# Row maxima, one group to a slot over eleven of the attention phase's twelve slots, with the context's split in the twelfth

## The chip, the cores and the metric

One core of a Trainium2 chip runs the whole program. The metric is the device time of one execution in microseconds (us); lower is better.

## What is computed

A decoder layer for 32 sequences ("batches") of 112 tokens of 256 numbers, with three parts, each followed by a residual sum and a layer norm: a gated linear attention, a cross-attention on a context of 375 rows of 128 numbers (16 heads of 16 numbers), and a feed-forward part. The change touches only the second:

```
qh = (q @ Wq + bq) in 16 heads;  kh, vh = (ctx @ Wk + bk), (ctx @ Wv + bv) in 16 heads
scores = einsum('bhqd,bhkd->bhqk', qh, kh) / 4
attn = softmax(scores);  out = attn @ vh;  x = layernorm(x + concat(out) @ Wo + bo)
```

## The kernel before, in words

`attention_phase` (L785) is a software pipeline over the 32 batches. One **step** of it belongs to batch b and has twelve **slots** (SLOTS, 0 to 11). Each engine runs its own copy of the loop, in program order, and the engines meet only at semaphores. Steps come in four forms (two parities, two buffers), so a Fori loop holds four of them (`steps`, L90) and the first and last ones are written out.

In slot s of step b TensorE first computes a quarter of the heads against a third of the context, transposed ("scores", four matmuls, L1006), and ScalarE takes the exponential of them into a ring of six tiles (L1122). In slots 1, 4, 7 and 10 TensorE multiplies three such tiles with V ("weighing", `weigh`, L962, L971). The exponential needs the row's maximum subtracted. It comes in by the matmul itself: row 126 of QS holds the negated maxima, against a row of ones in KS. So the maxima of a batch must be known before its step begins, and their scores are computed once more for them, untransposed, ahead of time:

- The 16 heads form eleven **groups** (HEADS, L802), g0 to g10, of two heads or one: g0, g2, g4, g6 and g8 have two, the others one.
- MAXIMA (L804) says in which slot which groups are treated, and for which batch: `(2, ...)` for batch b+2, `(1, ...)` for batch b+1. Before: slot 9 g0; slot 10 g1 and g2; slot 11 g3 (all for b+2); slots 0 to 4 g4 to g8, one each; slot 5 g9 and g10 (for b+1). Slots 6, 7 and 8 have none.
- TensorE: `row_scores(0)` (L1009) treats the slot's first group right behind the slot's scores, `row_scores(1)` (L1020) the second, behind the weighing. One matmul a head (L993). The even groups write two PSUM banks, the odd ones a third (`bank_of`, L857), so group g waits until group g-2 has been reduced (L990). g0 also waits until the stack of its batch (K and Q rows, in KS and QS) has landed and until the transposed maxima of the batch before have left the bank that they share (`mT_sb`, L988 and L989).
- VectorE: one reduction for each group (L1088), in the slot of the group.
- In slot 7 TensorE transposes the sixteen maxima of batch b+1 (L1019, after all eleven reductions) and then multiplies the attention's output of batch b-1 with Wo (L1041). ScalarE copies the transposed maxima to mT (L1148) in slot 8, and SyncE writes them into row 126 of QS by a DMA (L887). The scores of slot 0 of the next step wait for that DMA (L1000).

Around them, in VectorE's order of a step: slot 1 the high part of the context b+4 (L1065, a cast), slot 3 a shuffle for the softmax's sums (L1074), slot 4 the low part of the context (L1069), slot 6 the product aN (L1078, after ScalarE's rz, L1135), slot 8 the residual sum r and its statistics (L1093 to L1098), slot 11 x2 (L1105). The two parts of the context feed the keys of b+4 in slots 8 and 10 (k0 and k1, L938) and, a step later, the values in slots 2, 4 and 6. GpSimd splits the keys in three, SyncE writes them to DRAM (L905) and reads them back as a stack, six DMAs (`load_stack`, L869 to L878). SyncE works in program order too: k_parts (L905), then a wait for the context's low part and the next load of the raw context ctxr (L908 to L910), then the row of maxima (L887), then q_parts in every second step, then the stack.

A slot's groups inside TensorE's loop:

```
row_scores(0)
if slot % CHUNKS == 1: ... weigh(...)
if there(b + 1, B) and slot == 7: wait(max_done of all groups); transpose
row_scores(1)
if slot in work: project(...)      # k in 8, 10; v in 2, 4, 6; q in 5
```

Of the kernel before, what the change touches and what calls it, by code (L numbers as in the profile page):

```python
# [13 lines left out]
B, S, E = 32, 112, 256  # L14
# [58 lines left out]
def after(eng, sem, value):  # L73

    if not isinstance(value, int) or value > 0:
        eng.wait_ge(sem, value)


def apart(eng, m):


    eng.sem_inc(m.passed, 1)


def there(g, n):

    return not isinstance(g, int) or 0 <= g < n


def steps(eng, first, lo, hi, last, step):  # L90

    for g in range(first, lo):
        step(g, g // 2, g % 2)
    with eng.Fori(0, (hi - lo) // 2) as i:
        for k in range(2):
            step(i * 2 + (lo + k), i + lo // 2, k)
    for g in range(hi, last):
        step(g, g // 2, g % 2)
# [22 lines left out]
def high(eng, out, a):  # L121

    return eng.tensor_copy(out, a)  # L123
# [661 lines left out]
def attention_phase(nc, m, ctx, io):  # L785
    def sb(name, shape, dt=F32):
        return ctx.enter_context(nc.sbuf_tensor(name, shape, dt))
# [13 lines left out]
    RING = 6  # L801
    HEADS = [(0, 2), (2, 1), (3, 2), (5, 1), (6, 2), (8, 1), (9, 2), (11, 1), (12, 2), (14, 1), (15, 1)]  # L802
    GROUPS_OF = len(HEADS)
    MAXIMA = {9: (2, (0,)), 10: (2, (1, 2)), 11: (2, (3,)), 0: (1, (4,)), 1: (1, (5,)), 2: (1, (6,)), 3: (1, (7,)), 4: (1, (8,)), 5: (1, (9, 10))}  # L804
    PT = [sb(f"PT{k}", [128, W]) for k in range(RING)]
    nm = sb("nm", [S, NH], BF16)
    ones = sb("ones", [NH, SC], BF16)
# [39 lines left out]
    def maxima(b, j, slot, k):  # L847


        if slot not in MAXIMA:  # L850
            return B, None, None, ()
        ahead, groups = MAXIMA[slot]
        if ahead == 1:
            return b + 1, 1 - j, k if j == 0 else 1 - k, groups
        return b + 2, j, 1 - k, groups

    def bank_of(g, i):  # L857

        return 2 if g % 2 and g < GROUPS_OF - 1 else i

    with nc.Block() as block:
# [183 lines left out]
        @block.vector  # L1045
        def _(dve):
            dve.memset(QS[0][1][:, :, :], 0.0)
            dve.memset(KS[0][1][:, :, :], 0.0).then_inc(s["ones_done"], 1)
            dve.memset(ones[:, :], 1.0).then_inc(s["ones_done"], 1)
            dve.memset(pv_bank[:, :], 0.0)  # L1050
            dve.tensor_copy(idb[:, :], m.ident[:, :])
            for k in range(2):
                for j in range(2):
                    for c in range(CHUNKS):
                        dve.tensor_copy(V[k][:, j, c, :, DK:DK + 1], vmask[:, c:c + 1].to_broadcast([128, NH, 1]))

            def step(p, half, k):
                for j in range(2):
                    b = p * 2 + j
                    for slot in range(SLOTS):  # L1060
                        if slot == 1 and there(b + 4, B):
                            dve.wait_ge(s["ctx_in"], (b + 5) * 16)
                            after(dve, s["v_ps"], (b + 3) * CHUNKS)
                            apart(dve, m)
                            high(dve, ctxp[j][0][:, :], ctxr[:, :]).then_inc(s["ctx_high"], 1)  # L1065
                        if slot == 4 and there(b + 4, B):
                            dve.wait_ge(s["ctx_high"], b + 5)
                            apart(dve, m)
                            dve.tensor_tensor(ctxp[j][1][:, :], ctxr[:, :], ctxp[j][0][:, :], ALU.subtract).then_inc(s["ctx_low"], 1)  # L1069
                        if there(b - 1, B) and slot == 3:  # L1070
                            dve.wait_ge(s["aT_done"], b)
                            after(dve, s["lz_done"], b - 1)
                            apart(dve, m)
                            dve.stream_shuffle(zb[:, :], aT[:, :], [DK] * 32).then_inc(s["zb_done"], 1)  # L1074
                        if there(b - 1, B) and slot == 6:
                            dve.wait_ge(s["rz_done"], b)
                            after(dve, s["wo_ps"], b - 1)
                            dve.tensor_tensor(aN[:, :], aT[:, :], rz[:, :], ALU.mult).then_inc(s["aN_done"], 1)  # L1078
                        a, _, _, groups = maxima(b, j, slot, k)
                        if there(a, B):  # L1080

                            for g in groups:
                                first, n = HEADS[g]
                                dve.wait_ge(s["max_ps"], a * GROUPS_OF + g + 1)
                                if g == 0:
                                    after(dve, s["mT_ps"], a)
                                src = mx_pair if n == 2 else mx_bank[bank_of(g, 0)][0:S, 0:SC]
                                dve.tensor_reduce(nm[:, first:first + n], src, AX.X, ALU.max, negate=True).then_inc(s["max_done"], 1)  # L1088
                        if there(b - 1, B):
                            if slot == 8:  # L1090

                                dve.wait_ge(s["wo_ps"], b)
                                dve.tensor_tensor(r2[:, :], misc[0:S, 0:E], m.xres[:, bass.ds(b - 1, 1), :].rearrange("p a e -> p (a e)"), ALU.add).then_inc(s["r2_done"], 1)  # L1093
                                dve.wait_ge(s["r2_done"], b)
                                dve.bn_stats(st[:, :], r2[:, :]).then_inc(s["st_done"], 1)
                                dve.wait_ge(s["st_done"], b)
                                apart(dve, m)
                                dve.bn_aggr(mv[:, :], st[:, :]).then_inc(s["mv_done"], 1)  # L1098
                            if slot == 11:
                                dve.wait_ge(s["rstd_done"], b)  # L1100
                                after(dve, s["x2T_ps"], b - 2)
                                after(dve, s["x2_kept"], b - 2)
                                if there(b - 3, B):
                                    dve.wait_ge(lt_out[1 - j], ((b - 1) // 2 if isinstance(b, int) else p + j - 1) * 32)
                                dve.tensor_scalar(x2[1 - j][:, :], r2[:, :], mv[:, 0:1], rstd[:, 0:1], ALU.subtract, ALU.mult).then_inc(s["x2_done"], 1)  # L1105
            steps(dve, -1, 2, N - 4, N + 1, step)

        @block.scalar
        def _(act):
            act.preload_act_table_set(LOG_EXP)  # L1110

            def step(p, half, k):
                nk = 1 - k
                for j in range(2):
                    b = p * 2 + j
                    work = pieces(p, j)
                    for slot in range(SLOTS):
# [5 lines left out]
                        if there(b - 1, B):  # L1123
# [12 lines left out]
                            if slot == 10:  # L1136
# [2 lines left out]
                                act.wait_ge(s["lnv_done"], b)  # L1139
                                after(act, s["x2_done"], b - 1)  # L1140
                                act.activation(rstd[:, :], lnv[:, :], ACT.Exp, scale=-0.5).then_inc(s["rstd_done"], 1)
                        if there(b + 1, B) and slot == 8:

                            jj = 1 - j
                            act.wait_ge(s["mT_ps"], b + 2)
                            if there(b, B):
                                act.wait_ge(mrow_in[1 - jj], (p + 1) * 16)
                            act.activation(mT[:, :], mx_bank[0][0:NH, 0:S // 2].bitcast(BF16), ACT.Copy).then_inc(s["mT_sb"], 1)  # L1148
# [3 lines left out]
                        if slot - 1 in work:  # L1152
# [8 lines left out]
                            else:  # L1161
                                after(act, s["pv_ps"], (q - 3) * SLOTS)
                                act.activation(V[nk if j == 0 else k][:, 1 - j, i, :, 0:DK], pj[:, 0:E].rearrange("p (h d) -> p h d", h=NH), ACT.Identity, scale=vmask[:, i:i + 1]).then_inc(s["v_sb"], 1)
            steps(act, -1, 2, N - 4, N + 1, step)

        @block.gpsimd
# [477 lines left out]
```

## Time and profile before

| | us |
|---|---|
| median of 3 runs | 1103.59 |
| lowest, highest | 1099.37, 1103.65 |
| the profiled execution's own time | 1099.81 |
| its span | 1098.0 |
| TensorE busy (matmul) in the span | 933.6 (85%) |
| VectorE, ScalarE, GpSimd busy | 800.9, 578.1, 599.3 |

The span falls into three phases: the first runs to about 331 us, the attention phase from there to about 844 us, and the feed-forward part to the end. The busy time is of the whole span; a stage is read from its own stretch. A matmul's duration contains its passage through the array, and the next one starts before it ends, so that starts, not durations, show TensorE's pace.

### The profile page before, as it was taken

The page shows a single profiled execution, that of the slowest core. Times are in us where ns is not written, and L with a number is a line of the kernel's source. Part 1 is how long each engine was busy: PE and PEld are TensorE (multiplying, and loading weights), DVE is VectorE, ACT ScalarE, POOL GpSimd, SP SyncE. Part 2 cuts the span into 40 slices and gives each one's busy share as a digit, 9 for nine tenths or more (in the row PEclk, how much of TensorE's full clock was granted, in tenths as well). Part 3 has the DMA queues.
Part 4 walks back from the last instruction along what each step waited for, and adds up shares of the span by engine and source line. Part 5 has one row for each costly group of instructions (what it writes and reads, how often), then busy time and mean ns, then how long its engine had stood idle before and what let it go on. Part 6 is the DMA issues. An engine that isn't in the chain of part 4 may idle for free. (4 is left out here: it accounts for less than half of the span.)

```text
span 1098.0 us, 28115 instructions
## 1 busy us (share of the span) xinstructions
PE 933.6 (85%) x9336; PEld 768.3 (70%) x9336; DVE 800.9 (73%) x1526; ACT 578.1 (53%) x1188; POOL 599.3 (55%) x665
## 2 busy tenths in 40 slices
PE   3588888888663899999999999999884799999996
PEld 2577777778552677777777777777663588888886
DVE  3588888888747776677767777767663878888885
ACT  1566665755321566776666767666663223333332
POOL 4767668766657655556555566655301544333343
PEclk9699999999985999999999999999997799999998
DMA  4110101100134776676766676666521100000001
GB/s 130 34 27 18 34 17 33 33 17 17 35 86 121 174 178 151 170 177 154 177 161 157 164 178 164 162 164 168 140 49 54 47 5 22 22 21 20 19 19 34
DMA packets 84132, 97.54 MB, mean 89 GB/s; under 512 B 33074, under 2 KB 77172, under 8 KB 80884
## 3 DMA queue, kind: packets, MB, share of 16 engines
q1 hardware_dynamic: 84068, 96.73, 34.8%
q8 instruction: 36, 0.59, 0.2%
q14 instruction: 28, 0.23, 0.1%
HBM read 68.67 MB, written 27.87 MB: 88 GB/s over the span
## 5 line engine op out<-in xcount | busy, mean ns | idle before, releaser
L1122 ACT ACTIVATE PT<-bank 128x448 f32<-128x448 f32 x384 | 206.8, 550 | 142.1 <-PE bank L1006 138.8
L1088 DVE TENSOR_REDUCE nm<-bank 112x1 bf16<-112x375 f32 (+1 forms) x352 | 246.8, 723 | 33.4 <-PE bank L993 32.1
L993 PE MATMUL bank<-KS,QS 126*112 126x375 bf16 x512 | 148.2, 343 | 18.8 <-DVE nm L1088 11.0
L1006 PE MATMUL bank<-QS,KS 127*128 127x112 bf16 x1536 | 139.2, 213 | 7.0 <-DMA QS<-mT 4.5
L1518 POOL TENSOR_TENSOR hT<-h,hT 128x448 fp32r<-128x448 f32 x64 | 79.2, 1271 | 103.7 <-DVE hT L123 103.7
L123 POOL CAST kp<-kf 128x375 bf16<-128x375 f32 x64 | 45.7, 715 | 153.5 <-ACT kf L1157 139.4
L1006 PEld LDWEIGHTS bank<-QS,KS 127*128 127x128 bf16 x1536 | 98.1, 98 | 42.2 <-ACT PT L1122 8.4
L130 PEld LDWEIGHTS bank<-w,hT 128*112 128x112 f32 x768 | 92.0, 175 | 12.5 <-issue 6.0
L130 PE MATMUL bank<-w,hT 128*112 128x256 f32 x768 | 96.8, 281 | 3.3 <-POOL hT L1518 3.1
L971 PE MATMUL bank<-PT,V 128*17 128x112 f32 x3072 | 98.7, 261 | 0.3 <-ACT aT L1127 0.2
L130 PE MATMUL bank<-xp,w 128*128 128x448 f32 x384 | 92.3, 376 | 1.0 <-DVE w L1444 1.0
L1483 ACT ACTIVATE h<-bank,b 128x448 f32<-128x448 f32 x64 | 40.8, 637 | 99.1 <-PE bank L1353 96.7
L477 PE MATMUL bank<-qh,kh 128*112 128x112 f32 x640 | 75.8, 274 | 16.0 <-DVE aT L625 16.0
L993 PEld LDWEIGHTS bank<-KS,QS 126*112 126x112 bf16 x512 | 54.3, 131 | 48.1 <-DVE nm L1088 36.7
L1093 DVE TENSOR_TENSOR r<-bank,xres 112x256 f32<-112x256 f32 x32 | 13.6, 425 | 100.4 <-PE bank L1041 100.4
L477 PEld LDWEIGHTS bank<-qh,kh 128*112 128x112 f32 x640 | 70.8, 185 | 18.6 <-DVE aT L625 17.9
L971 PEld LDWEIGHTS bank<-PT,V 128*17 128x17 f32 x3072 | 66.0, 97 | 22.9 <-issue 14.3
L130 PEld LDWEIGHTS bank<-xp,w 128*128 128x128 f32 x384 | 74.0, 194 | 9.0 <-DVE w L1444 1.7
L130 PE MATMUL bank<-xp,w_inp 128*128 128x224 f32 x384 | 52.8, 298 | 31.0 <-POOL xp L733 31.0
L761 POOL TENSOR_TENSOR kh<-kk,dec 128x256 f32<-128x256 f32 (+1 forms) x64 | 44.6, 697 | 59.7 <-ACT dec L719 59.7
L130 PEld LDWEIGHTS bank<-xp,w_inp 128*128 128x128 f32 x384 | 49.9, 211 | 35.4 <-issue 20.5
L123 DVE CAST hT<-h 128x448 fp32r<-128x448 f32 x64 | 70.3, 1169 | 0.0
(180 smaller groups left out, 2084.2 us busy)
## 6 DMA issues: line engine op xcount, KB each, us to landing
k_parts<-kp SPq DMA_DIRECT2D x32, 562.5 KB, 4.9
KS<-k_parts SPq DMA_DIRECT2D x32, 562.5 KB, 5.4
KS<-k_parts SPq DMA_DIRECT2D x32, 375.0 KB, 6.1
ctxr<-in_ctxT SPq DMA_DIRECT2D x32, 187.5 KB, 4.5
KS<-k_parts SPq DMA_DIRECT2D x32, 187.5 KB, 6.2
q_parts<-qp SPq DMA_DIRECT2D x16, 336.0 KB, 3.6
QS<-q_parts SPq DMA_DIRECT2D x32, 168.0 KB, 5.7
xT<-in_xT SPq DMA_DIRECT2D x16, 224.0 KB, 2.9
```

The source lines that it names most:

```text
L123: return eng.tensor_copy(out, a)
L130: mm = pe.matmul(out, a[x], b[y], start=start and i == 0, stop=stop and i == 2)
L477: mm = pe.matmul(a_bank[(k * LEVELS + l) % 2][0:S, j * S:(j + 1) * S], kh[k][:, l, j, :], qh[k][:, l, j, :], start=True, stop=True)
L761: pool.tensor_tensor(blocks(kh[k][:, l], run), blocks(kk, run), blocks(dec[:, l], run), ALU.mult)
L971: mm = pe.matmul(pv_bank[32 * i:32 * i + VW, u * S:(u + 1) * S], V[k][:, j, c, u * 4 + i, :], PT[(j * SLOTS + slot) % RING][:, i * S:(i + ...
L993: mm = pe.matmul(mx_bank[bank_of(g, h - first)][0:S, 0:SC], QS[kk][jj][0:SHIFT_ROW, h, :], KS[kk][jj][0:SHIFT_ROW, h, :], start=True, stop ...
L1006: mm = pe.matmul(st_bank[slot % 2][:, i * S:(i + 1) * S], KS[k][j][:, u * 4 + i, CHUNK[c]:CHUNK[c] + 128], QS[k][j][:, u * 4 + i, :], star ...
L1088: dve.tensor_reduce(nm[:, first:first + n], src, AX.X, ALU.max, negate=True).then_inc(s["max_done"], 1)
L1093: dve.tensor_tensor(r2[:, :], misc[0:S, 0:E], m.xres[:, bass.ds(b - 1, 1), :].rearrange("p a e -> p (a e)"), ALU.add).then_inc(s["r2_done" ...
L1122: act.activation(PT[(j * SLOTS + slot) % RING][:, :], st_bank[slot % 2][:, 0:W], ACT.Exp).then_inc(s["pt_done"], 1)
L1483: act.activation(h[:, t, :], h_bank[t % len(h_bank)][:, 0:FT], ACT.Gelu, bias=b1[:, t:t + 1]).then_inc(s["gelu_done"], 1)
L1518: pool.tensor_tensor(hT[1][:, t, :], h[:, t, :], hT[0][:, t, :], ALU.subtract).then_inc(s["h_low"], 1)
```

## The change

MAXIMA gets one group in each of eleven slots: g0 to g3 in slots 8, 9, 10 and 11 (for b+2), g4 to g10 in slots 0 to 6 (for b+1). Slot 7 alone has none. Both parts of the context's split are now made in slot 7 of VectorE's order, one behind the other. ScalarE copies the transposed maxima in slot 7 in place of slot 8. The second call of `row_scores` finds no group any more.

```
-    MAXIMA = {9: (2, (0,)), 10: (2, (1, 2)), 11: (2, (3,)), 0: (1, (4,)), 1: (1, (5,)), 2: (1, (6,)), 3: (1, (7,)), 4: (1, (8,)), 5: (1, (9, 10))}
+    MAXIMA = {**{8 + g: (2, (g,)) for g in range(4)}, **{g - 4: (1, (g,)) for g in range(4, GROUPS_OF)}}
...
-                        if slot == 1 and there(b + 4, B):
+                        if slot == 7 and there(b + 4, B):
                             dve.wait_ge(s["ctx_in"], (b + 5) * 16)
                             after(dve, s["v_ps"], (b + 3) * CHUNKS)
                             apart(dve, m)
                             high(dve, ctxp[j][0][:, :], ctxr[:, :]).then_inc(s["ctx_high"], 1)
-                        if slot == 4 and there(b + 4, B):
                             dve.wait_ge(s["ctx_high"], b + 5)
                             apart(dve, m)
                             dve.tensor_tensor(ctxp[j][1][:, :], ctxr[:, :], ctxp[j][0][:, :], ALU.subtract).then_inc(s["ctx_low"], 1)
...
-                        if there(b + 1, B) and slot == 8:
+                        if there(b + 1, B) and slot == 7:
 
                             jj = 1 - j
                             act.wait_ge(s["mT_ps"], b + 2)
```

## Rows read from the trace of the kernel before

**Rows 1.** Busy time of each engine (instructions), clock, DMA share, GB/s in one step

```profile
514.84:529.68 14.84, 14.28 (x195) 10.82 (x192) 10.75 (x21) 10.41 (x26) 10.43 (x13) 1.00 0.62 156
```

**Rows 2.** Weight loads' waits over ten steps, 500 to 648.4 us: total, times, longest

```profile
PEld bank L993 <- DVE nm L1088: 10.0, 30, 0.5
```

**Rows 3.** TensorE's order of time in one step: start, duration, line, tiles, count

```profile
532.18 0.36 PE L1006 MATMUL bank<-QS,KS 127*128 127x112 bf16 x4
532.65 0.53 PE L993 MATMUL bank<-KS,QS 126*112 126x375 bf16 x2
...
534.47 0.33 PE L993 MATMUL bank<-KS,QS 126*112 126x375 bf16 x1
535.05 0.37 PE L993 MATMUL bank<-KS,QS 126*112 126x375 bf16 x1 [0.25 <-DVE nm L1088]
...
537.61 0.21 PE L1019 MATMUL bank<-idb,nm 112*16 112x112 bf16 x1
...
539.57 0.36 PE L1006 MATMUL bank<-QS,KS 127*128 127x112 bf16 x4
...
540.35 0.37 PE L1006 MATMUL bank<-QS,KS 127*128 127x112 bf16 x4
540.88 0.52 PE L993 MATMUL bank<-KS,QS 126*112 126x375 bf16 x2 [0.16 <-issue]
...
543.70 0.36 PE L1006 MATMUL bank<-QS,KS 127*128 127x112 bf16 x4
544.00 0.53 PE L993 MATMUL bank<-KS,QS 126*112 126x375 bf16 x2
```

**Rows 4.** VectorE's order of time in the same step

```profile
531.65 0.94 DVE L1088 TENSOR_REDUCE nm<-bank 112x2 bf16<-112x750 f32 x1 [0.16 <-PE bank L993]
...
533.60 0.55 DVE L1069 TENSOR_TENSOR ctxp<-ctxr,ctxp 128x376 fp32r<-128x376 f32 x1
534.07 1.93 DVE L1088 TENSOR_REDUCE nm<-bank 112x2 bf16<-112x750 f32 x3
535.92 0.68 DVE L1078 TENSOR_TENSOR aN<-aT,rz 128x448 f32<-128x448 f32 x1
539.88 0.42 DVE L1093 TENSOR_TENSOR r<-bank,xres 112x256 f32<-112x256 f32 x1 [3.29 <-PE bank L1041]
...
540.91 0.18 DVE L1098 BATCH_NORM_AGGREGATE mv_a<-st_a 112x2 f32<-112x6 f32 x1
541.44 1.40 DVE L1088 TENSOR_REDUCE nm<-bank 112x2 bf16<-112x750 f32 x2 [0.34 <-PE bank L993]
543.00 1.45 DVE L1088 TENSOR_REDUCE nm<-bank 112x2 bf16<-112x750 f32 x2 [0.16 <-PE bank L993]
```

**Rows 5.** ScalarE's order of time in the same step

```profile
535.11 0.57 ACT L1135 ACTIVATE rz<-lz 128x448 f32<-128x448 f32 x1
...
540.41 0.23 ACT L1148 ACTIVATE mT<-bank 16x112 bf16<-16x112 bf16 x1
```

**Rows 6.** SyncE's order of time: its DMAs of one step, and of the stack

```profile
520.92 0.41 SPq L905 DMA_DIRECT2D k_parts<-kp  x1
521.67 0.37 SPq L910 DMA_DIRECT2D ctxr<-in_ctxT  x1
525.91 0.58 SPq L887 DMA_DIRECT2D QS<-mT  x1
...
530.15 2.13 SPq L878 DMA_DIRECT2D QS<-q_parts  x3
```

**Rows 7.** DMA issues of 500 to 560 us: KB each, median us to landing

```profile
k_parts<-kp SPq DMA_DIRECT2D x4, 562.5 KB, 5.0
...
ctxr<-in_ctxT SPq DMA_DIRECT2D x4, 187.5 KB, 4.4
...
QS<-mT SPq DMA_DIRECT2D x4, 3.5 KB, 1.7
```

**Rows 8.** Page, costliest groups: the scores' row of the whole span

```profile
L1006 PE MATMUL bank<-QS,KS 127*128 127x112 bf16 x1536 | 139.2, 213 | 7.0 <-DMA QS<-mT 4.5 <-ACT PT L1122 1.8 <-DMA KS<-ones 0.7
```

More of the change, by code:

```diff
@@ L803, in attention_phase @@
     GROUPS_OF = len(HEADS)
-    MAXIMA = {9: (2, (0,)), 10: (2, (1, 2)), 11: (2, (3,)), 0: (1, (4,)), 1: (1, (5,)), 2: (1, (6,)), 3: (1, (7,)), 4: (1, (8,)), 5: (1, (9, 10))}
+    MAXIMA = {**{8 + g: (2, (g,)) for g in range(4)}, **{g - 4: (1, (g,)) for g in range(4, GROUPS_OF)}}
     PT = [sb(f"PT{k}", [128, W]) for k in range(RING)]
@@ L1060, in step @@
                     for slot in range(SLOTS):
-                        if slot == 1 and there(b + 4, B):
+                        if slot == 7 and there(b + 4, B):
                             dve.wait_ge(s["ctx_in"], (b + 5) * 16)
@@ L1065, in step @@
                             high(dve, ctxp[j][0][:, :], ctxr[:, :]).then_inc(s["ctx_high"], 1)
-                        if slot == 4 and there(b + 4, B):
                             dve.wait_ge(s["ctx_high"], b + 5)
@@ L1141, in step @@
                                 act.activation(rstd[:, :], lnv[:, :], ACT.Exp, scale=-0.5).then_inc(s["rstd_done"], 1)
-                        if there(b + 1, B) and slot == 8:
+                        if there(b + 1, B) and slot == 7:
                             jj = 1 - j
```

## The prediction

> **What bounds the kernel now.** I read the view by stretches first, for one step of the attention phase. In 14.84 us TensorE's matmuls are busy for 14.28, VectorE for 10.75, ScalarE for 10.41, at a granted clock of 1.00, its upper level (2.4 GHz) [rows 1]. The reader is to see that TensorE's program order sets the step, and that the other engines matter where TensorE waits for them. TensorE's weight loads are busy for 10.82 only [rows 1]. The view of waits then names the largest of their idle times: 10.0 us in ten steps for VectorE's maxima, three times a step [rows 2].
>
> The order of time shows where these are. I take starts, not busy time. Four matmuls of scores take 0.36 to 0.37 with the last one's 0.213 in it [rows 3, 8]: 0.052 from one start to the next, 0.21 for four. A head of the maxima takes 0.19 (0.52 less the last one's 0.33). Then TensorE stood still
>
> - in slot 4 for 532.65 - 532.18 - 0.21 = 0.26: g8 waits for the reduction of g6, which ends at 532.59 [rows 3, 4];
> - in slot 5 for 535.05 - 534.47 - 0.19 = 0.39: g10 waits for g8's reduction. Three reductions stand in a row from 534.07 (1.93), and g8's, the second, is done just before 535.05;
> - in slot 9 for 540.88 - 540.35 - 0.21 = 0.32: g0 waits for mT, which ScalarE copies from 540.41 to 540.64 [rows 5];
> - in slot 0 for 544.00 - 543.70 - 0.21 = 0.09: g4 waits for g2's reduction, which ends at 543.94.
>
> Together 1.06 us of 14.84. This is the most that the change can take from one step.
>
> Matmul busy time leaves 14.84 - 14.28 = 0.56 us a step as room, and the starts leave twice as much. The Trainium skill (Perfetto Trace Analysis, Identifying the Most-Contended Engine) says that matmul busy time is a poor measure of headroom and that the busy share of weight loads is to be taken. By the matmuls' busy share, the sum below would have to stay under 29 x 0.56 = 16 us; by the weight loads' (10.82 of 14.84) it could be over 100 us, though waits that the change doesn't touch are among these. The trace sides with the page in direction only, and I go by the starts.
>
> **The change, part by part.** No instruction is added or dropped: 16 heads, eleven reductions, two parts of the split, one copy, the same DMAs. Only places change. I count from the start of slot 8 (539.57 before).
>
> *g0 to g3, slots 8 to 11.* g0 stands at 0.21. Its reduction begins 0.56 after the matmul (540.88 to 541.44) and takes 0.94: done at 1.71. Slot 8 is 0.78 without g0, so slot 9 starts at 0.78 + 0.38 = 1.16, slot 10 at 1.16 + 0.40 = 1.56, and g2 could begin at 1.77, when g0 is reduced: no wait. But VectorE has r and its statistics behind g0 in slot 8. Before, this chain took 539.88 to 541.09 = 1.21 in an empty stretch. Now it ends at 1.71 + 1.21 = 2.92, g1 at 3.40 (0.48, from 1.40 less 0.94), g2 at 4.32. g4 may begin at 4.37. By its own work TensorE would have it at 4.13 - 0.32 + 0.21 = 4.02. **So the wait in slot 0 grows from 0.09 to 0.35, while that of slot 9 (0.32) goes.** Gain of this half: 0.06. What is late next here is the statistics' chain, and behind it rstd on ScalarE and x2 in slot 11, which have no one waiting before slot 1.
>
> *The copy of mT, slot 7.* g0 needs it a slot sooner. The transposition is at 537.61 and Wo's products keep TensorE until 539.57, so the copy (0.23) in slot 7 lies beside them: cost nothing. If that cover went, g0 would wait for it as in slot 9 now, 0.3. The v copy queued behind it on ScalarE comes 0.3 later; k0 needs that bank only in slot 8.
>
> *g4 to g8, slots 0 to 4.* Same work between g6 and g8: the wait of 0.26 stays.
>
> *g9 and g10, slots 5 and 6.* g10 is half a slot and the query's product away from g8: 0.39 goes, and g10's 0.19 is merely moved. The danger is the transposition in slot 7, which waits for g10's reduction, behind aN on VectorE. From the start of slot 5's scores (534.26): rz ends at 1.42 [rows 5], aN at 2.15 with 0.05 for the hand-over, g10's reduction (0.55) at 2.70, and the transposition stands at 3.35 - 0.39 = 2.96. Margin 0.21.
>
> *The split, slot 7.* 0.55 for the low part [rows 4] and no more than that for the high one; in slots 7 and 8 VectorE was empty for 3.29 [rows 4], so they cost nothing there, and k0 has Wo's 1.9 us of cover. Removed from slots 1 and 4, they shorten queues that nobody waited on, but for the trio: in slot 4 the low part stood just ahead of it.
>
> *Queues that the split is moved past.* SyncE waits for the low part before it issues ctxr, and ctxr stands ahead of the row of maxima. Before, ctxr went at 521.67, 0.75 behind k_parts, and the row at 525.91 [rows 6]. Now the low part is done about 1.3 us before slot 8, ctxr goes then, and the row behind it about 0.5 before slot 8, where it was 1.17 behind it. The row is thus 1.7 us sooner, but behind 187.5 KB of ctxr and the rest of k_parts. It landed in 1.7 [rows 7]; the bounds are -1.7 (nothing in the way) and + 2.7 (it takes ctxr's 4.4). I take half the gain. Scores waited 4.5 us in all for that row over the span [rows 8]; of that 2 go. The stack's last DMA (issued by 532.3) is followed by g0 at 540.88, some 4 us after a landing like ctxr's; a slot less and 0.45 less still leave over 2. A delay costs nothing up to there.
>
> *Ends of the phase.* In the first steps the stack of a batch is only just there, and g0 now stands ahead of k0. By slot 8's length, 0.8 each in two steps: 1.5 lost (between 0 and 3).
>
> **Sum.** 0.06 + 0.39 = 0.45 a step. Batches 1 to 29 have all groups: 29 x 0.45 = 13.0, plus 2, less 1.5: 13.5 us. The profiled execution's own time of 1099.8 becomes 1086.3. That execution stands 3.8 below the median (1103.59), so for the median I say 1090. Per-step bounds: 0.1 (the chain on VectorE runs longer when nothing lies between its parts, and the margin of 0.21 is used up) to 0.75 (the chain costs nothing in slot 0), so 3 to 23 us.
>
> **The rivals.**
>
> *A, forecast, 0.60:* as above, 1085 to 1097.
>
> *B, more is won, 0.11.* If r's chain overlaps with g1's reduction, or scores of slot 0 come late for another reason, the wait in slot 0 stays at 0.09. Then 0.71 a step, 21 us: 1082. Against it: VectorE works in order and each link of the chain waits for the one before.
>
> *C, the wait only moves, 0.20.* The transposition in slot 7 finds g10 unreduced. The margin of 0.21 falls if rz slips behind the v copy on ScalarE (0.47 in the order of time), and then 0.3 is lost there, and another 0.1 in slot 0. 0.05 a step is left, 1 to 2 us: 1102. For it: the margin is the smallest of all. Against: rz stands ahead of the v copy in the program.
>
> *D, slower, 0.09.* The row of maxima gets stuck behind ctxr. Place: SyncE's queue, then scores in slot 0, where all of TensorE waits. It is needed at 3.8 from slot 8's start and leaves at -0.5. Landing in 1.7 it has 2.6 to spare. It decides from a landing time of 4.3 on; with k_parts' 5.0 behind ctxr's 0.4 of issue, it would come about 1.0 late, 0.55 a step net of the gain of 0.45: 16 us slower than before, 1120. Against: k_parts has already run for some 3 us when the row goes.
>
> That the change doesn't do what it says is excluded by the table: every group keeps one slot, in order.
>
> **How the numbers follow.** About 0.5% (5.5 us) can be told from no change. A and B are faster (0.71 + 0.01 of C), C is mostly the same, D slower. The likeliest is A: 1090. The range leaves out D, C's upper end and B's lower half: 1080 to 1101.
>
> **What would show it.** Right: the step of 14.84 becomes 14.4; the single matmul of g10 has no idle time in front; slot 8 shows g0 right behind the scores; slot 0's distance from scores to g4 grows from 0.30 to about 0.55; r begins about 1.7 after slot 8 instead of 0.3; mT's copy lies under Wo's products. Wrong: idle time in front of the transposition (C), scores of slot 0 waiting for the row (D), or g4's distance still at 0.30 (B).

## The result and the profile after

The changed kernel takes 1089.18 us (median of 4 runs, 1085.06 to 1090.95) against 1103.62 for the kernel before on the same chip: ratio 0.987, 95% interval 0.984 to 0.990, faster by 1.3%. 1090 was forecast. The profiled execution's span is 1086.0 where it was 1098.0.

The view by stretches, one step of the changed kernel (columns as in [rows 1]):

```profile
514.41:528.82 14.41, 14.12 (x199) 10.69 (x194) 10.98 (x21) 10.52 (x26) 9.43 (x14) 1.00 0.59 157
```

The step went from 14.84 to 14.41, at the same granted clock of 1.00 (the upper level). The waits of the weight loads over ten steps, beside [rows 2]:

```profile
PEld bank L130 <- ACT V L1162: 4.6, 11, 0.4
...
PEld bank L993 <- DVE nm L1087: 2.7, 10, 0.3
```

VectorE's maxima are in this view once a step and no longer three times. But there is a wait that was not there before: a value product (L130) waits for ScalarE's eviction of V. TensorE's order of time shows where, beside [rows 3]:

```profile
520.22 0.36 PE L1006 MATMUL bank<-QS,KS 127*128 127x112 bf16 x4
520.42 0.49 PE L993 MATMUL bank<-KS,QS 126*112 126x375 bf16 x2
...
521.63 0.36 PE L1006 MATMUL bank<-QS,KS 127*128 127x112 bf16 x4
521.94 0.53 PE L993 MATMUL bank<-KS,QS 126*112 126x375 bf16 x2
...
524.09 0.36 PE L1006 MATMUL bank<-QS,KS 127*128 127x112 bf16 x4
524.38 0.53 PE L993 MATMUL bank<-KS,QS 126*112 126x375 bf16 x2
...
527.40 0.36 PE L1006 MATMUL bank<-QS,KS 127*128 127x112 bf16 x4
527.87 0.53 PE L993 MATMUL bank<-KS,QS 126*112 126x375 bf16 x2
...
530.62 0.36 PE L1006 MATMUL bank<-QS,KS 127*128 127x112 bf16 x4
530.82 0.33 PE L993 MATMUL bank<-KS,QS 126*112 126x375 bf16 x1
531.32 0.62 PE L130 MATMUL bank<-wvp,ctxp 128*128 128x256 f32 x3 [0.18 <-ACT V L1162]
```

With 0.21 for the scores and 0.19 for a head, as before: slot 8 has g0 right behind the scores, no wait (0.32 before, in slot 9); slot 10, where g2 waits for the reduction of g0, 521.94 - 521.63 - 0.21 = 0.10; slot 0, 0.08 (0.09 before); slot 4, 0.26 (unchanged); slot 6, behind g10, 531.32 - 530.82 - 0.19 = 0.31, new, where slot 5 had 0.39. Sum 0.75 for 1.06 before. The rest of the 0.43 saved is mostly in the query's product, which has 0.76 from its start to the next scores (529.86 to 530.62) and had 0.85 before (535.25 to 536.10). Why it is longer behind g10 was not tested.

VectorE and ScalarE around these two places, beside [rows 4, 5]:

```profile
520.94 0.94 DVE L1087 TENSOR_REDUCE nm<-bank 112x2 bf16<-112x750 f32 x1 [2.10 <-PE bank L993]
521.80 0.41 DVE L1092 TENSOR_TENSOR r<-bank,xres 112x256 f32<-112x256 f32 x1
...
522.93 1.91 DVE L1087 TENSOR_REDUCE nm<-bank 112x1 bf16<-112x375 f32 x3
...
530.94 0.62 DVE L1077 TENSOR_TENSOR aN<-aT,rz 128x448 f32<-128x448 f32 x1 [0.33 <-ACT rz L1134]
531.48 0.54 DVE L1087 TENSOR_REDUCE nm<-bank 112x1 bf16<-112x375 f32 x1
```

```profile
529.89 0.54 ACT L1121 ACTIVATE PT<-bank 128x448 f32<-128x448 f32 x1 [0.35 <-PE bank L1006]
530.34 0.57 ACT L1134 ACTIVATE rz<-lz 128x448 f32<-128x448 f32 x1
530.80 0.47 ACT L1162 ACTIVATE V<-bank,vmask 128x256 f32<-128x256 f32 x1
...
532.96 0.25 ACT L1147 ACTIVATE mT<-bank 16x112 bf16<-16x112 bf16 x1 [0.22 <-PE bank L1019]
```

r stands behind g0's reduction, as forecast, and the chain from r up to g1 lasts from 521.80 to 522.93. The eviction of V ends at 531.27, and the product that needs its bank starts at 531.32. The copy of mT lies under the product with Wo.

### The profile page after: what moved, and what is told of

It reads as the page before. It is cut to its first block and busy times, and to the rows that moved or that the text cites. A ratio compares the mean times of both kernels' runs of the same rounds, so it can differ in the third digit from the quotient of the medians.

```text
span 1086.0 us, 28115 instructions
## 1 busy us (share of the span) xinstructions
PE 933.0 (86%) x9336; PEld 768.4 (71%) x9336; DVE 803.0 (74%) x1526; ACT 582.0 (54%) x1188; POOL 572.3 (53%) x665
## 5 line engine op out<-in xcount | busy, mean ns | idle before, releaser
L123 POOL CAST kp<-kf 128x375 bf16<-128x375 f32 x64 | 31.8, 497 | 161.4 <-ACT kf L1156 147.0
L130 PEld LDWEIGHTS bank<-w,hT 128*112 128x112 f32 x768 | 92.1, 175 | 12.3 <-issue 6.0
L130 PE MATMUL bank<-w,hT 128*112 128x256 f32 x768 | 96.7, 282 | 3.3 <-POOL hT L1517 3.0
L130 PE MATMUL bank<-xp,w 128*128 128x448 f32 x384 | 92.5, 377 | 0.8 <-DVE w L1443 0.8
L130 PEld LDWEIGHTS bank<-xp,w 128*128 128x128 f32 x384 | 74.2, 195 | 8.7 <-DVE w L1443 1.4
L130 PE MATMUL bank<-xp,w_inp 128*128 128x224 f32 x384 | 53.8, 302 | 29.4 <-POOL xp L733 29.4
L130 PEld LDWEIGHTS bank<-xp,w_inp 128*128 128x128 f32 x384 | 50.9, 214 | 34.2 <-issue 20.5
L130 PE MATMUL bank<-wvp,ctxp 128*128 128x256 f32 x288 | 61.6, 323 | 12.7 <-ACT V L1162 7.1
L993 PEld LDWEIGHTS bank<-KS,QS 126*112 126x112 bf16 x512 | 54.5, 131 | 22.3 <-DVE nm L1087 14.4
```

What stands on the lines that cost most here:

```text
L130: mm = pe.matmul(out, a[x], b[y], start=start and i == 0, stop=stop and i == 2)
L993: mm = pe.matmul(mx_bank[bank_of(g, h - first)][0:S, 0:SC], QS[kk][jj][0:SHIFT_ROW, h, :], KS[kk][jj][0:SHIFT_ROW, h, :], start=True, stop ...
```

## The experiments

Each is compared with the kernel before on its own chip; between experiments the ratios are compared. The step is given beside them: the mean distance in the trace from one product with Wo to the next, over sixteen steps. It is 14.84 us in the kernel before and 14.42 in the changed one, and it is finer than the ratios, since it leaves out the other phases of the program.

### One part of the change at a time

`e1_split`: MAXIMA and the copy as before, the split in slot 7.

> Only the context's split is moved to slot 7; the groups of the maxima and the copy of mT stay as before. Theory W (each part of the change is worth the waits that it removes, and the spread of the groups is worth little by itself): the low part no longer stands ahead of the three reductions of slot 4, so g8 is reduced 0.45 us sooner and g10's wait in slot 5 (0.39) goes; but slot 6's value product then stands before ScalarE's eviction of the one before it, as in the changed kernel, and gives back some 0.3. Step 14.84 to 14.70, time 0 to 6 us less than before. Rival G (the spread of the groups is what pays): g10's wait stays, 0 to 1 us less.

`e2_copy`: only

```
-                        if there(b + 1, B) and slot == 8:
+                        if there(b + 1, B) and slot == 7:
```

> Only the copy of mT is moved from slot 8 to slot 7. Theory W: the wait of g0 in slot 9 (0.32 us a step) goes, and the row of maxima is written some 2 us sooner, so that no scores wait for it: step 14.84 to 14.5, 9 to 13 us less than before, nearly the whole gain of the change. Rival G: g0 was only let through sooner to meet the next wait (g2 in slot 10 behind the statistics on VectorE), 0 to 3 us less.

`e3_split_copy`: these two together, MAXIMA as before.

> The split and the copy in slot 7, but the groups as before, two to slots 5 and 10 and none to 6, 7 and 8. Theory W: both waits go, the one of slot 4 stays, the value product of slot 6 waits for ScalarE in any case: step 14.4, the time of the changed kernel within 2 us. Rival G: at least 5 us slower than the changed kernel.

`e4_groups`: only

```
-    MAXIMA = {9: (2, (0,)), 10: (2, (1, 2)), 11: (2, (3,)), 0: (1, (4,)), 1: (1, (5,)), 2: (1, (6,)), 3: (1, (7,)), 4: (1, (8,)), 5: (1, (9, 10))}
+    MAXIMA = {**{8 + g: (2, (g,)) for g in range(4)}, **{g - 4: (1, (g,)) for g in range(4, GROUPS_OF)}}
```

> Only the groups are spread, one to a slot; the split stays in slots 1 and 4 and the copy of mT in slot 8. Theory W: g0 in slot 8 now stands ahead of ScalarE's copy behind the exponential of slot 8, and waits some 1.0 us a step with k0 queued behind it, against 0.7 that is gained: 5 to 20 us slower than before. Rival G: faster than before by 5 us or more.

| | split in 7 | copy in 7 | groups spread | ratio to before, 95% interval | median us | step, us |
|---|---|---|---|---|---|---|
| e1_split | yes | | | 0.996, 0.994 to 0.998 | 1098.46 | 14.68 |
| e2_copy | | yes | | 0.989, 0.988 to 0.991 | 1090.15 | 14.55 |
| e3_split_copy | yes | yes | | 0.988, 0.985 to 0.991 | 1089.60 | 14.39 |
| e4_groups | | | yes | 1.020, 1.016 to 1.023 | 1124.01 | 15.57 |
| the change | yes | yes | yes | 0.987, 0.984 to 0.990 | 1089.18 | 14.42 |

Theory W holds in the first three; in e4 its direction holds and its size does not. **One number, the slot of a copy of 16 x 112 numbers, brings most of the change's gain**: 0.29 of 0.42 us a step. The ratios alone can't tell it from the whole. The split brings 0.16 by itself, and the two add up in e3. The spread of the groups, which gives the change its name, adds nothing measurable to split and copy; by itself it costs 2%. TensorE's order of time in e4_groups shows the price:

```profile
534.99 0.36 PE L1006 MATMUL bank<-QS,KS 127*128 127x112 bf16 x4
536.30 0.52 PE L993 MATMUL bank<-KS,QS 126*112 126x375 bf16 x2 [0.95 <-ACT mT L1148]
```

g0 waits 1.1 us in slot 8 (536.30 - 534.99 - 0.21), since the copy, left in slot 8, comes behind that slot's exponential. The earlier copy is thus what makes the earlier g0 possible, and worth having without it. The loss was expected at 5 to 20 us and is some 22, 0.73 a step: theory W counted all of g10's wait as gained, but in e4 too the value product of slot 6 then waits (531.66 - 531.16 - 0.19 = 0.31), where nothing of the split has moved:

```profile
531.16 0.33 PE L993 MATMUL bank<-KS,QS 126*112 126x375 bf16 x1
531.66 0.63 PE L130 MATMUL bank<-wvp,ctxp 128*128 128x256 f32 x3 [0.18 <-ACT V L1163]
```

In e2_copy the same view shows g0 in slot 9 with no wait:

```profile
538.52 0.37 PE L1006 MATMUL bank<-QS,KS 127*128 127x112 bf16 x4
538.73 0.49 PE L993 MATMUL bank<-KS,QS 126*112 126x375 bf16 x2
```

What scores wait for, over the whole span, in e1_split, where the copy is late:

```profile
  DMA QS<-mT: 8.9, 8
  ACT PT L1121: 8.4, 35
```

and in e2_copy, where that DMA is no longer among them:

```profile
  ACT PT L1122: 10.6, 39
  issue: 5.5, 35
```

In e1_split the split alone removes g10's wait, and the value product's wait takes its place, with the groups where they were. TensorE, slots 5 and 6:

```profile
521.39 0.53 PE L993 MATMUL bank<-KS,QS 126*112 126x375 bf16 x2
521.76 0.92 PE L941 MATMUL bank<-x1T,wq 128*128 x4
522.51 0.36 PE L1006 MATMUL bank<-QS,KS 127*128 127x112 bf16 x4
523.02 0.63 PE L130 MATMUL bank<-wvp,ctxp 128*128 128x256 f32 x3
```

g9 and g10 go through together; then the product stands 0.51 behind the scores' start, where 0.18 was enough before (536.10 to 536.28).

### The two waits that are left

`e5_evict_first`: on the changed kernel, in ScalarE's slot 5 the block of rz goes behind the evictions, and in VectorE's slot 6 the block of aN behind the reduction.

```
-                            if slot == 5:
-                                act.wait_ge(s["lz_done"], b)
...
+                        if there(b - 1, B) and slot == 5:
+                            act.wait_ge(s["lz_done"], b)
...
```

> The changed kernel, with ScalarE's eviction of the second value product ahead of rz in slot 5, and VectorE's reduction of g10 ahead of aN in slot 6. Theory V (slot 6's value product waits 0.33 us a step for that eviction, which stands behind the exponential and rz, and this ate most of what g10's spread had won): the wait goes, aN comes 0.5 later but still under the weighing and the transposition. Step 14.41 to 14.1, 8 to 10 us less than the changed kernel. Rival L (TensorE is so full that each wait removed comes back at the next one, or the wait is that of a bank and not of ScalarE's order): within 2 us of the changed kernel; or aN late stops the product with Wo by 0.3 and more.

`e6_g8_behind_weighing`: on the changed kernel, in slot 4 alone, `row_scores(0)` is called behind the weighing.

```
-                        row_scores(0)
+                        late = slot in (4,)
+                        if not late:
+                            row_scores(0)
...
-                        row_scores(1)
+                        if late:
+                            row_scores(0)
```

> The changed kernel, with g8 behind the weighing of slot 4 and not ahead of it. Theory V: g8's wait of 0.26 for g6's reduction has the weighing's 0.7 us in front and goes; g9 and g10 have slots of their own and don't wait for g8's later reduction. Step 14.41 to 14.15, 7 us less than the changed kernel. Rival L: the 0.26 comes back in slots 5 and 6, within 2 us of the changed kernel.

`e7_both`: both edits.

> Both edits together on the changed kernel. Theory V: the two waits are apart and add up, step 13.8 to 13.85, 15 to 18 us less than the changed kernel. Rival L: less than 60% of the sum of the two single ones.

`e8_both_old_groups`: both edits on e3_split_copy, so with the old MAXIMA.

> The same two edits on the kernel with the split and the copy in slot 7 but the groups as before, g9 and g10 both in slot 5. If the spread of the groups is of use only as room: g10, right behind g9, now waits some 0.3 us for the later reduction of g8, step 14.0 to 14.1, some 6 to 8 us slower than with the groups spread. If the spread is of no use at all: the same time as with the groups spread.

| | ratio to before, 95% interval | median us | over the changed kernel's 0.987 | step, us |
|---|---|---|---|---|
| e5_evict_first | 0.979, 0.977 to 0.981 | 1079.58 | -0.8% | 14.07 |
| e6_g8_behind_weighing | 0.975, 0.973 to 0.976 | 1076.72 | -1.2% | 14.10 |
| e7_both | 0.966, 0.965 to 0.968 | 1067.51 | -2.1% | 13.76 |
| e8_both_old_groups | 0.982, 0.981 to 0.984 | 1085.14 | -0.5% | 14.26 |

Theory V holds: each wait was real and they add up, by the ratios (0.8 and 1.2 against 2.1) and by the steps (0.35 and 0.32 against 0.66). e7_both is faster than both kernels. Slot 6 in e5_evict_first, where the product follows g10 at once:

```profile
515.01 0.33 PE L993 MATMUL bank<-KS,QS 126*112 126x375 bf16 x1
515.06 0.63 PE L130 MATMUL bank<-wvp,ctxp 128*128 128x256 f32 x3
515.53 0.37 PE L1006 MATMUL bank<-QS,KS 127*128 127x112 bf16 x4
```

From g10 to the next scores 0.52, 0.96 in the changed kernel (530.82 to 531.78). Some 0.13 of these 0.44 comes back one slot on, at the product with Wo. It now stands 0.28 behind the transposition, where it was 0.15 (532.67 to 532.82). In e7_both, with the same edit, aN ends at 512.12:

```profile
512.09 0.21 PE L1021 MATMUL bank<-idb,nm 112*16 112x112 bf16 x1
512.37 1.95 PE L1044 MATMUL bank<-wo,aN 128*112 128x256 f32 x8
```

This is rival L's late aN, smaller than the 0.3 that it asked for. Slot 4 in e7_both:

```profile
507.57 0.36 PE L1006 MATMUL bank<-QS,KS 127*128 127x112 bf16 x4
507.92 0.77 PE L971 MATMUL bank<-PT,V 128*17 128x112 f32 x24
508.62 0.53 PE L993 MATMUL bank<-KS,QS 126*112 126x375 bf16 x2
...
509.35 0.37 PE L1006 MATMUL bank<-QS,KS 127*128 127x112 bf16 x4
```

The slot takes 1.78 where it took 2.09 (527.40 to 529.49): 0.31 and not only the wait of 0.26. So e6 gave more than expected: 29 steps of 0.31 are 9 us, and the ratios say 13 with some 4 to either side. e7 gave more as well, 23 us by the ratios and 19 by its steps, for an expected 15 to 18.

e8 shows what the spread is good for. With g9 and g10 in one slot, TensorE waits in slot 5:

```profile
503.63 0.33 PE L993 MATMUL bank<-KS,QS 126*112 126x375 bf16 x1
504.26 0.37 PE L993 MATMUL bank<-KS,QS 126*112 126x375 bf16 x1 [0.30 <-DVE nm L1087]
```

0.63 - 0.19 = 0.44 for g8's reduction, which now comes later. The spread is room, worth nothing until something uses it, and then 1.6% (0.966 against 0.982). That is twice what was expected. A step of e8 is 0.50 longer than one of e7, where 0.3 had been expected; this wait is 0.44 of it, and the rest was not taken apart.

### Is the statistics' chain just hidden?

`e9_stats_twice`: on the changed kernel, one more `bn_stats` of r into a tile that nobody reads, between r and its statistics.

```
+                                dve.bn_stats(st_b[:, :], r2[:, :]).then_inc(s["stb_done"], 1)
                                 dve.bn_stats(st[:, :], r2[:, :]).then_inc(s["st_done"], 1)
```

> The changed kernel, with the statistics of r computed a second time into a tile that nobody reads, so that VectorE's chain between g0 and g1 is one link longer (0.43 us busy, 0.45 from start to start). Theory K (that chain is just hidden: g4 in slot 0 starts right behind g2's reduction, which stands behind the chain, so any more of it is paid in full): g4 starts 0.45 later after slot 8's start (4.16 to 4.6), step 14.41 to 14.85, 12 to 14 us slower than the changed kernel. Rival F (the chain has room, and slot 0's small wait is of another origin): step 14.41 to 14.5, 0 to 3 us slower.

Ratio 0.997 (0.994 to 1.000), median 1099.15: 1.0% slower than the changed kernel, some 11 us with 4 to either side (12 to 14 expected), for an instruction whose result nobody uses. Slot 8's start and slot 0 in its trace:

```profile
508.23 0.36 PE L1007 MATMUL bank<-QS,KS 127*128 127x112 bf16 x4
...
512.10 0.36 PE L1007 MATMUL bank<-QS,KS 127*128 127x112 bf16 x4
512.72 0.53 PE L994 MATMUL bank<-KS,QS 126*112 126x375 bf16 x2 [0.26 <-DVE nm L1088]
```

g4 starts 4.49 behind slot 8's start; in the changed kernel 524.38 - 520.22 = 4.16. The 0.33 between them is the link's length from start to start on VectorE (510.25 to 510.60, 0.35), where 0.45 was expected from the link before it. The step is 14.75, 0.33 longer as well. Theory K holds: g4 starts behind g2's reduction already in the changed kernel, with a wait below 0.1 us, and all that is added to the chain is paid.

## Why the prediction was right, and where it wasn't

The forecast was case A: a step of 14.4 and 1090 us. The step is 14.41 and the time 1089.18. But the two terms of a step were off by 0.21 and 0.23, one down and one up, and that they cancelled was luck.

**Slots 8 to 0: 0.06 forecast, 0.27 measured.** g4 was put at 4.37 behind slot 8's start and is at 4.16 (4.43 before). The mechanism was right: the reduction of g2 stands behind the statistics, r starts 521.80 - 520.22 = 1.58 after slot 8's start (1.7 forecast), and e9 shows the chain to be what g4 hangs on. The term was mis-sized: the chain and the reductions were added up by their durations. On VectorE the next instruction starts before the last one's end: r starts 0.86 after g0's reduction does (0.94 long), and r's chain takes 1.13 up to g1's start, not 1.21. With g0's reduction starting 0.72 after slot 8's start, not 0.77, that is the 0.21. So slot 0's wait, forecast to grow from 0.09 to 0.35, stayed at 0.08, and the distance from its scores to g4, the sign that was named, is 0.29 (524.09 to 524.38) where 0.55 was forecast. A wait of 0.10 for g0's reduction in slot 10 was forecast as none. (The 0.48 for g1 should read 0.46 by its own working, 1.40 less 0.94; the sum for g1 and g2 is not touched.)

**Slots 5 and 6: 0.39 forecast, 0.16 measured for slots 0 to 7 together.** That g10's wait goes was right. "Same work" hid what comes late next: ScalarE evicts V behind the exponential and rz, up to 1.78 after slot 5's scores begin (529.49 to 531.27). Slot 6's product had been late enough for it only because TensorE had stood waiting in slot 5: before, it started 2.02 after slot 5's scores (534.26 to 536.28), and without the 0.39 it would have been 1.63. e1 and e4 show the wait as soon as g10's goes, and e5 removes it. The step of the prediction that failed is the one that looked for the next late thing only at the transposition, and not in the projections' own bank.

**Which part pays.** The split was said to shorten "queues that nobody waited on, but for the trio". e1 shows that it removes g10's wait without any spread of groups; the prediction credited this to the spread. Behind it is a misread row: of the three reductions from 534.07, g8's is the first, not the second, since it ends at 534.07 + 0.94 = 535.01. Between g7's reduction and it stood the low part alone (533.60, 0.55) [rows 4]. The spread removes the same wait in another way, by moving g10 out of its place, so that the gain is there once, whichever of the two is made.

**The copy** cost nothing, as forecast, and its gain was split over two entries, g0's wait and the row of maxima; that it is worth 0.29 a step without any other part was not seen. The row was issued 519.68 - 520.22 = -0.54 from slot 8's start (-0.5 forecast) and landed in 2.1 us (median of four; 1.7 before, [rows 7]):

```profile
519.09 0.37 SPq L910 DMA_DIRECT2D ctxr<-in_ctxT  x1
519.68 0.58 SPq L887 DMA_DIRECT2D QS<-mT  x1
```

No scores wait for it any more, so the half that was taken of that gain was too little, and rival D had no ground. **Rival C:** the margin at the transposition held. g10's reduction ends at 532.02, the transposition starts at 532.67; rz kept its place. **Rival B's** sign, slot 0 at 0.09, is there, but its 0.71 a step is not, because of ScalarE's eviction.

**Ends of the phase.** The wait forecast there is in the trace: g0 waits for its stack's last rows twice, 1.70 and 0.29, near the 1.5 that was put down. What it cost can't be told from these traces: the first product with Wo starts at 388.17 in both, but the phase ahead, which the change does not touch, ended 2.6 later in the changed kernel's.

**The headroom.** Matmul busy time left 0.56 us a step [rows 1]. e7_both saves more than that:

```profile
512.09:525.84 13.75, 13.69 (x199) 10.70 (x190) 10.81 (x22) 10.41 (x26) 9.51 (x13) 1.00 0.72 177
```

1.09 us a step, and the matmuls' busy time itself fell from 14.28 to 13.69, with no matmul dropped. A part of a wait lies inside the duration of the matmuls before it: in slot 4 of the changed kernel the scores end at 527.76 by their duration and g8 starts at 527.87, so the view has 0.11 idle where the starts have 0.26. The Trainium skill (Perfetto Trace Analysis, Identifying the Most-Contended Engine) says that matmul busy time is a poor measure of headroom; the trace agrees. The weight loads' share, 73% before and 78% now, moved the right way, but says nothing of how much of the remaining 22% can be had; the starts did.

## What to carry to other kernels

When a gain is expected from a reordering, try its parts alone: here moving a small copy by one slot was worth two thirds of the whole change, and the large part was only room for a later edit. Add up an engine's queue by starts and not by durations. And ask of every wait that is removed which bank, eviction or queue was on time only because of it.

## What the runs showed of the hardware that was not expected

GpSimd's first cast of the keys became a third shorter on average in the changed kernel, with no edit to it. The page's groups of the kernel before and the changed one:

```profile
L123 POOL CAST kp<-kf 128x375 bf16<-128x375 f32 x64 | 45.7, 715 | 153.5 <-ACT kf L1157 139.4
```

```profile
L123 POOL CAST kp<-kf 128x375 bf16<-128x375 f32 x64 | 31.8, 497 | 161.4 <-ACT kf L1156 147.0
```

The mean is 497 ns in e1, e3 and e7 as well, which have the split in slot 7, and 793 and 791 ns in e2 and e4, which have it in slots 1 and 4 like the kernel before (715). In the step shown of the kernel before, one such cast ran from 530.07 to 531.39 (1.32 us), across VectorE's own cast of the context (530.69 to 531.04); in slot 7 GpSimd has no cast of the keys to be met. The mean hides two lengths. Of the twenty such casts from 500 to 648.4 us in the kernel before, eight last 1.32, each with a cast of the context inside it, and twelve last 0.50 and meet none; the ones of the changed kernel in the same stretch all last 0.50. The next instruction of GpSimd moves with them: it starts 1.40 after the long cast (531.47) and 0.57 after a short one (527.18 to 527.75). The Trainium skill (SBUF — State Buffer, Who interferes with whom) says that a copy or cast on VectorE and an instruction on GpSimd can claim the same pair of ports, and that the one issued first has them for its whole length, while the other stops. That only casts that meet are longer agrees with that; the order and the size do not: GpSimd's cast began 0.62 before VectorE's and was the one held up, and it was 0.82 longer for a cast of 0.35. Why was not tested. None of TensorE's waits in these steps is put down to GpSimd, so no cost of it shows in the time.
